# Attention with quantized operands: the product stage loads 19 of each 32 key rows

### Which function is being tuned?

```python
qkv = fake_quant(x) @ fake_quant(w_qkv) + b_qkv
q, k, v = ...                       # (32, 12, 273, 16) each
attn = jnp.einsum('bhnd,bhmd->bhnm', fake_quant(q), fake_quant(k)) * scale
attn = fake_quant(jax.nn.softmax(attn, axis=-1))
out = jnp.einsum('bhnm,bhmd->bhnd', attn, fake_quant(v))
```

### What does the change do?

Each of the four key transfers of a batch takes 19 rows (16 channels and the 3 offset rows) in place of 32, into 19 partitions in place of 32. The memset of `k` covers the 13 rows left out, which nothing writes later. Transfers, their order, their semaphores and all arithmetic stay.

```diff
                 def load(it, s):
                     at = bass.ds((it * 2 + s) * (3 * NE), 3 * NE)
                     for j in range(4):
-                        r = slice(32 * j, 32 * j + 32)
+                        r = slice(32 * j, 32 * j + DH + 3)
                         sp.dma_start(k[r, s, j, :, :].rearrange("p g n -> p (g n)"), T["QK"][1, r, at]
                                      ).then_inc(qk_loaded[s], 16)
                     sp.dma_start(q[:, s, :, :].rearrange("p g n -> p (g n)"), T["QK"][0, :, at]).then_inc(qk_loaded[s], 16)
```

### Where does the old version spend its time?

One profiled execution on the slowest core, in us unless ns is written; L12 is line 12 of the kernel. 1 busy time (PEld: TensorE's weight loads), 2 busy tenths in 40 slices (PEclk: granted clock), 3 DMA queues, 4 the chain that ended last, 5 costly groups with the idle time before them and its releaser, 6 DMA issues. The chain is left out here.

```text
span 2289.6 us, 38118 instructions
## 1 busy us (share of the span) xinstructions
PE 1546.6 (68%) x10786; PEld 1140.6 (50%) x10786; DVE 1618.5 (71%) x3503; ACT 1210.3 (53%) x3150; POOL 425.2 (19%) x754
## 2 busy tenths in 40 slices
PE   4888388888888456674444444229999367777768
PEld 4888277777777345452111111015555246666647
DVE  4788345555565478798999999619999658777751
ACT  2444233322333022367999999628888345555531
POOL 5111100000000100011111111036555222222210
PEclk9898678888888678896555555559999779999986
DMA  7566200000000122273111111013333341111110
GB/s 162 166 171 168 78 1 1 8 8 8 8 8 8 31 71 79 85 232 116 29 37 29 37 29 37 20 40 97 94 95 95 108 136 55 54 54 54 46 28 3
DMA packets 104895, 148.23 MB, mean 65 GB/s; under 512 B 17852, under 2 KB 87260, under 8 KB 104610
## 3 DMA queue, kind: packets, MB, share of 16 engines
q1 hardware_dynamic: 103322, 145.88, 22.5%
q0 software_dynamic: 1536, 1.90, 0.4%
HBM read 98.52 MB, written 49.83 MB: 65 GB/s over the span
## 5 line engine op out<-in xcount | busy, mean ns | idle before, releaser
L1339 ACT ACTIVATE rw_ps<-rw_ps,rw_nb 128x273 f32<-128x273 f32 x864 | 406.1, 939 | 3.6 <-DVE rw_nb L1322 3.6
L1339 ACT ACTIVATION_READ_ACCUMULATOR rw_ps<-rw_ps,rw_nb 128x1 f32 x864 | 400.2, 685 | 0.0
L1319 DVE TENSOR_REDUCE rw_nm<-rw_ps 128x2 f32<-128x546 f32 x448 | 313.6, 700 | 16.8 <-PE rw_ps L1301 13.9
L1301 PE MATMUL rw_ps<-rw_qk 32*128 32x273 bf16 x768 | 155.5, 404 | 198.1 <-ACT rw_ps L1339 187.2
L1641 ACT ACTIVATE pr_e<-pr_ps 128x819 f32<-128x819 f32 x288 | 234.4, 854 | 48.4 <-PE pr_ps L1593 28.4
L1657 DVE TENSOR_SCALAR pr_p<-pr_e 128x819 bf16<-128x819 f32 x288 | 201.8, 753 | 36.4 <-ACT pr_e L1641 11.9
L1301 PEld LDWEIGHTS rw_ps<-rw_qk 32*128 32x128 bf16 x768 | 39.5, 99 | 314.0 <-ACT rw_ps L1339 290.5
L1593 PE MATMUL pr_ps<-pr_q,pr_k 128*128 128x273 bf16 x768 | 140.8, 286 | 53.2 <-DMA pr_q<-kept_QK 43.6
L307 PE MATMUL im_psx<-im_weff,im_xt 120*128 120x193 f32 x784 | 144.2, 349 | 8.3 <-DMA im_xt<-in_xcol 7.2
L307 PEld LDWEIGHTS im_psx<-im_weff,im_xt 120*128 120x128 f32 x784 | 142.3, 206 | 9.0 <-DMA im_xt<-in_xcol 7.4
L2016 PE MATMUL out_ps<-fin_w2h,out_hh 128*112 128x192 f16 x468 | 121.4, 259 | 0.0
(11 more groups left out here) (332 smaller groups left out, 3726.6 us busy)
## 6 DMA issues: line engine op xcount, KB each, us to landing
im_xt<-in_xcol SPq DMA_DIRECT2D x49, 480.0 KB, 9.6
kept_QK<-qk_qko SPq DMA_DIRECT2D x32, 411.0 KB, 2.7
rw_qk<-kept_QK SPq DMA_DIRECT2D x32, 411.0 KB
pr_k<-kept_QK SPq DMA_DIRECT2D x128, 51.4 KB
pr_q<-kept_QK SPq DMA_DIRECT2D x32, 205.5 KB
qz_yt<-kept_Y SPq DMA_DIRECT2D x32, 204.8 KB
out_hin<-kept_H SPq DMA_DIRECT2D x26, 252.0 KB, 2.9
out<-out_out SPq DMA_DIRECT2D x26, 252.0 KB, 2.4
```

Of the source, the lines that this page charges most:

```text
L1301: ins = pe.matmul(ps[:, bank + c, 0:N], qk[r, s, 0, g, t * 128:(t + 1) * 128], qk[r, s, 1, g, 0:N], start=True, stop=True)
L1319: v.tensor_reduce(nm[:, s, at], ps[:, bank:bank + w, 0:N], AX.X, ALU.max, negate=True).then_inc(maxed, 1)
L1339: ins = act.activation(ps[:, bank + c, 0:N], ps[:, bank + c, 0:N], ACT.Exp, bias=nb[:, s, i:i + 1], scale=alpha, accum_out=zz[:, s, i:i + 1])
```

### How long did it take before?

| | before |
|---|---|
| median of 3 runs | 2284.33 us |
| lowest to highest | 2278.08 to 2290.49 us |
| the profiled execution: time, span | 2291.4 us, 2289.6 us |
| its mean granted clock of TensorE | 0.792 |
| busy share: PE, DVE, ACT, POOL | 68%, 71%, 53%, 19% |
| hardware DMA queue, share of 16 engines | 22.5% |
| key transfers (`pr_k<-kept_QK`) | 128, 51.4 KB each |
| query transfers (`pr_q<-kept_QK`) | 32, 205.5 KB each |

### Did it help?

The edit cost 0.62% of the run time.

The changed kernel takes 2303.42 us (median of 6 runs, 2297.80 to 2304.27), the kernel before 2289.06 us (6 runs, 2278.08 to 2295.00). Ratio 1.0062, 95% interval [1.0036, 1.0089]: slower, by 14 us of the medians, between 8 and 20 by the interval. The profiled execution of the changed kernel took 2297.8 us, its span is 2296.0 us; that of the kernel before took 2291.4 us.

The account below looks back on a forecast made before the run. VectorE (94.65 of 100 us busy) and TensorE (92.99) were taken to set the product stage's pace, not the loads. The terms summed to 0 to -0.5 us of 2284: 2283.5 us, range 2275 to 2293 from run spread.

Parts of the forecast that it names:

- the spread: Product stage, key transfers of 19 rows: an uneven but wide spread, one or two rows to an engine, costing nothing.
- strongest rival: Product stage: all 19 rows of each key transfer fall to one DMA engine; about 2390 us; chance of slower 0.12.
- The rival's price: 76 packets at 95 ns on one engine take 7.2 us in place of 0.8; about 2390 us in all.
- the forecast's own sum: For the one-engine case: load time less 3 us spare, some 3.5 us lost in each of 30 batches.
- The spare time: Product-stage load: landed at 1610.39, slot wanted by TensorE about 1613.5, so some 3 us spare; GpSimd has time too.
- The start of the stage: Product stage: first matmul 4.4 us after first key issue, mostly issue and latency; at most 0.5 us saved.
- the later wait for the small copies of keys: Start of the product stage: this wait hides even the at most 0.5 us saved before the first matmul.
- The bytes saved: Product-stage key transfers: 13 of 32 packets dropped from each of 128, 2.7 MB in all, shortening nothing.
- the issue time: SyncE's queue: does not follow rows; 0.47 us for a 32-row key transfer, 0.35 us for the 128-row query transfer.

### Why was the prediction wrong?

The forecast was no change, 2283.5 us (2275 to 2293), with a chance of 0.12 for slower; measured were 2303.42 against 2289.06 us, ratio 1.0062 [1.0036, 1.0089].

**The main cause: 19 rows put all key packets on one DMA engine.** In the product stage each of the four key transfers of a batch moves one packet per row. With 32 rows the packets spread over the engines (DMA share 0.39 to 0.44 while the load runs); with 19 the share is 0.06 to 0.07, one engine of sixteen, at 20 to 24 GB/s, for all four transfers in flight. The 4-byte packets in the traces, read as one for every engine that takes part, agree: a key transfer leaves 16 of them with 32 rows, 1 with 19, 10 with 20 and 1 with 31. The lone engine's 76 key packets at 69 ns are 5.2 us of work per batch, and keys and queries have landed 7.8 us after the first issue in place of 4.6, although 40% fewer key bytes move. With 20 rows in each transfer the kernel took 2288.41 us, ratio 1.0013 [0.9987, 1.0038], the landing was back at 4.6 us and the share of the keys alone at 0.25. With 31 rows, one fewer than before, it took 2347.65 us, ratio 1.0254, and again one engine worked, 23 to 25 GB/s. So the cause is the number of rows as it divides, not their amount. The Trainium skill states the rule in "DMA: Bandwidth & Descriptors", section "Why a DMA increments its semaphore by 16 and not by 1": the chip looks at the slowest dimension of both sides that is longer than 1 and "picks the largest k ≤ 16 that divides both of those dim sizes". The same section says that a transfer issued by SyncE takes the lowest-numbered k of the 16 engines. The runs agree at all four sizes: 32 and 20 rows (16 and 10 engines by the rule) are fast, 19 and 31 (one engine) are slow; and that the share stays at one sixteenth with four transfers in flight agrees with all of them falling to the same engine.

**The step that failed first: the spread.** The forecast named this very case, all rows of a transfer on one engine, as its strongest rival, and then expected "one or two rows to an engine" without a row that showed it, so the choice between the two was a guess. No transfer of the product stage had a row count like 19, without a divisor from 2 to 16, but an earlier stage of the kernel before did hold a hint. There 64 stores of 77 rows each are issued between 399.8 and 792.4 us, and they leave 704 small packets (window 399.5 to 795 us):

```profile
DMA packets 5635, 3.82 MB, mean 10 GB/s; under 512 B 704, under 2 KB 5632, under 8 KB 5632
```

That is 11 for each store, and 11 is the largest divisor of 77 up to 16; an uneven spread over all engines would have left 16, as every transfer of the product stage did (3712 over 29 x 8 transfers). Read in this way, the trace spoke for the rival.

**The rival's price was wrong too: 2390 us, against 2303.** A packet was put at 95 ns, from the mean traffic of many packet kinds spread over 5.6 busy engines; the lone engine shows 69 ns. And the delay was put at 6.4 us per batch (7.2 less 0.8); it is 3.2 us, since most of the old 4.6 us was issue and latency, beside which the engine's work now runs. With a delay of 3.2 us the forecast's own sum, less 3 us of spare, would have come to 0.2 us in each of 30 batches, some 6 us. That is too little, because the spare was wrong as well.

**The spare time was read at the wrong consumer.** The forecast gave the load some 3 us of spare, until TensorE wants the first score of the sample just loaded, and said that GpSimd has time to spare. The chain behind the load is longer: GpSimd copies the last keys and then builds the padded values, which in the batch read were ready 10.1 us after the first issue, and TensorE used them at 11.1 us. The spare was 1.0 us there, and 0.5 to 2.7 us over the batches. With the late landing the values are ready at 12.7 us, and TensorE waits 31 times, 31.5 us in all. With the values issued and built ahead of the keys this wait is gone, but only a part of the loss with it: the 19-row kernel then took 2294.06 us, ratio 1.0018 [0.9993, 1.0042], and the 32-row kernel in the same order 2283.50 us, so 19 rows still cost 10.6 us. The faster order wants the next sample after 7.97 us, and TensorE now waits for the queries in 15 batches. The late landing is the cause in both; which consumer pays for it depends on the order.

**Why 31.5 us of waits cost only 9 us.** A batch went from 8.16 to 8.48 us, 0.32 us for a wait of about 1 us. TensorE did not set the pace alone: before, it waited 15.6 us for VectorE's rounding at the same instructions, and after, no wait of that kind stands there.

```profile
PE pr_ps L1612 <- DVE pr_p L1657: 15.6, 25, 1.0
```

That the new wait takes the place of such ones is read from the waits, not tested. The loop's 9.3 us and 1.8 us at the two ends of the stage are the 11.1 us that the profiles show; the rest of the 14 us between the medians is inside the interval of 8 to 20 us and has no cause that the traces show.

**The start of the stage.** The forecast had at most 0.5 us to gain before the first score. The first score came 8.0 us after the first key issue in place of 4.4, so 3.6 us were lost there; the later wait for the small copies of keys hid most of it, as forecast, and the loop began 0.8 us later.

**What held.** The bytes saved are worth nothing here: with 20 rows the key transfers fell from 51.4 to 32.1 KB, and the time stayed. The load's amount was off the path; its engine count was not. That the issue time does not follow the number of rows held too, though the forecast's 0.47 us for a key transfer has the gaps between issues in it (the issue alone has a median of 0.33 us).

### What carries over to other kernels?

Before a transfer is cut to the rows that hold data, look at how its row count divides: 20 rows ran on many engines and 19 on one, so padding up to a number with a large divisor up to 16 was cheaper than saving bytes. On a load that is not the limit the saving has nothing to win and the spread much to lose. A DMA share of 0.06 at some 24 GB/s in a narrow window is the sign of a single busy engine, and the count of packets under 512 B, over the number of transfers, gave the number of engines at every row count in these traces: 16 for 32, 11 for 77, 10 for 20, 1 for 19 and 31. When spare time is read for a load, follow it through every copy behind it to the last consumer; the first one flatters.

### What did the runs show of the hardware that was not expected?

- The issue time of a key transfer on SyncE's queue went with how its rows divide and not with their number: medians of 0.33 us with 32 rows, 0.31 with 20, but 0.25 with 19 and with 31.
- Behind 31-row key transfers the issue of the query transfer itself took 1.36 us (median) in place of 0.35. The store of 64 rows, which nobody changed, landed after 3.8 us in place of 2.0 with 19 rows, and after 6.3 us with 31.
- The same GpSimd copies of the last keys took a median of 462 ns with 32 rows and 275 ns with 19, where they run later in the batch; with the values first 463 ns with 32 rows and 268 ns with 19. What they share time with was not tested.
- Issuing and building the values ahead of the keys, with 32 rows, made a batch 7.97 us in place of 8.16 (ratio 0.9975 [0.9950, 0.9999]), though TensorE had waited for the values only once before (1.2 us). VectorE's rounding fell from a mean of 753 to 726 ns; why was not tested.
